# A gated attention layer with routed experts on one core: expert weights by DMA and by register offset, the norm on another engine, loops unrolled

## The chip, the cores and the metric

The kernel runs on one core of one Trainium2 chip. The metric is the device time of that core in microseconds, the median of three runs. TensorE multiplies matrices, VectorE, ScalarE and GpSimd work on elements, and SP (SyncE) issues most of the DMAs. Each engine takes its own instructions in order and waits on semaphores.

## The reference

Tokens x are 32 sequences of 128 tokens with 128 features, all float32. A first block adds masked attention over a context of the same size, merged by a 128x128 matrix, with a tanh gate. A second block is the part that this change concerns, a routed feed-forward with eight experts (E = 8, F = 512):

```
h = layernorm(x)
probs = softmax(h @ Wr);  e = argmax(probs);  p = max(probs)
out = x + tanh(g_ffn) * p * (gelu(h @ W1[e] + b1[e]) @ W2[e] + b2[e])
```

Each token uses one expert alone, chosen by the data.

## The kernel before

**First part.** Eight groups of four sequences go through attention, the residual, the statistics of the second layernorm, the router and the ranking of tokens by expert. Every token becomes a row of 134 numbers (x, mean, variance, 1/std, gate, token number, shift). GpSimd writes the rows of each sequence by an indirect DMA into a table in device memory that is sorted by expert, 32 scatters in all (`scatter`, L370 to L382). SP loads all inputs at the start, the three expert arrays last (L287 to L289): `w1` (W1 with b1, 516 numbers a partition for each expert), `w2` and `b2`, 2 MB, 2 MB and 0.5 MB, and writes zeros into a part of the table (L292).

**Tables.** When all counts are there, VectorE works out (L768 to L791) for each of 39 tiles of 128 rows (TILES = 4096/128 + 7) its expert number (`e_i`), the row of the table where it starts (`st_i`), and which rows to skip, and releases the semaphore `tables`.

**Tile stage.** Each tile s then passes these steps.
- SP: loads the start from SBUF into a register, waits for a free one of six `hx` buffers (the `staged` and `normed_t` of tile s-6), and issues the DMA of 128 rows (L296 to L304). It reads the first three starts before it waits for the rows (L310).
- ScalarE: normalises the rows (`norm_tile`, L507), copies the transpose out of PSUM (`turn_copy`, L514), applies gelu in four pieces with the bias column of `w1s` (`gelu`, L523).
- TensorE: transpose of tile s (`turn`, L1002), first product of tile s-1, four matmuls with the weights `w1s` (`up`, L1012), second product of tile s-2, four matmuls that stream `w2s` (`down`, L1023). A float32 matmul appears as two passes in the profile, so a product is x8. `down` of tile s waits for `tile_done` of tile s-3, whose PSUM buffer it takes.
- VectorE: copies the gate and token number (`stage`, L809), works out gate x b2 + x (L811), copies the expert's weights from the resident arrays into `w1s` and `w2s` at a register's offset (`stage_weights`, L821 and L825), and for the tile four back makes the row index (L834) and the result (`finish`, L836), which releases `tile_done`. For every six tiles it loads six expert numbers into registers (`load_experts`, L797).
- GpSimd: writes the result rows to the output by an indirect DMA (`store`, L414).

The first nine tiles stand in the code one by one, the other thirty are five turns of a loop of six tiles on SP, ScalarE, VectorE and TensorE, and GpSimd has a loop of three. At its start TensorE runs 16 matmuls to warm up (L963).

Of the kernel before, what the change touches and what calls it, by code (L numbers as in the profile page):

```python
# [21 lines left out]
P = 128  # L22
B, S, D = 32, 128, 128
E, F = 8, 512
# [40 lines left out]
def build(nc, x, ctx_n, ctx_t, mask, gates_b, wm_wr, w_1, w_2, b_2, out):  # L65
    with ExitStack() as stack:
# [16 lines left out]
        w1 = sb("w1", [P, E, F + FC])  # L83
        w2 = sb("w2", [P, E, F])
# [16 lines left out]
        t_f = sb("t_f", [P, ROWS * STEP])  # L101
# [49 lines left out]
        past = sb("past", [P, ROWS * STEP, E - 1])  # L151
        tmp_a = sb("tmp_a", [P, ROWS * STEP, E - 1])
        tmp_b = sb("tmp_b", [P, ROWS * STEP, E - 1])
        ef = sb("ef", [P, ROWS * STEP])
        prior = sb("prior", [P, ROWS * STEP])
        nsel = sb("nsel", [P, ROWS * STEP])
        nsel2 = sb("nsel2", [P, ROWS * STEP])
        k1 = sb("k1", [P, ROWS * STEP])
        k128 = sb("k128", [P, ROWS * STEP])
        stf = sb("stf", [P, ROWS * STEP])  # L160
        thr = sb("thr", [P, ROWS * STEP])
        skip = sb("skip", [P, ROWS * STEP])
        e_i = sb("e_i", [P, ROWS, EROW], I32)
        st_i = sb("st_i", [P, ROWS * STEP], I32)

        hx = [sb(f"hx{u}", [P, PW]) for u in range(STEP)]
        gp = [sb(f"gp{u}", [P, 2]) for u in range(STEP)]
        xz = [sb(f"xz{u}", [P, D]) for u in range(STEP)]
        hln = [sb(f"hln{u}", [P, D]) for u in range(UN)]
        htt = [sb(f"htt{u}", [P, P]) for u in range(UN)]  # L170
        w1s = [sb(f"w1s{u}", [P, F + FC]) for u in range(UN)]
        w2s = [sb(f"w2s{u}", [P, F]) for u in range(STEP)]
        act = [sb(f"act{u}", [P, F]) for u in range(UN)]
        oidx = [sb(f"oidx{u}", [P, 1], I32) for u in range(UN)]
        ob = [sb(f"ob{u}", [P, D]) for u in range(UN)]
# [18 lines left out]
        w_in = sem("w_in")  # L194
# [50 lines left out]
        tile_in = [sem(f"tile_in{u}") for u in range(STEP)]  # L245
        normed_t = sem("normed_t")
        w1_staged = sem("w1_staged")
        w2_staged = sem("w2_staged")
        staged = sem("staged")
# [6 lines left out]
        store_begun = sem("store_begun")  # L256
        tile_out = [sem(f"tile_out{u}") for u in range(UN)]
# [4 lines left out]

        def tile(s, i):
            return s if i is None else i * STEP + s

        def lap(s, i, slots):

            return s // slots if i is None else i * (STEP // slots) + s // slots
# [4 lines left out]
        def _(sp):  # L273
# [22 lines left out]
            def start_of(s, i=None):  # L296
                return sp.value_load(st_i[0:1, bass.ds(tile(s + LEAD, i), 1)], min_val=0, max_val=E * REGION - P)
# [12 lines left out]
            sp.wait_ge(row_out, 16 * B)  # L310
            for s in range(FIRST):
                load(s, None, starts[s] if s < UN else start_of(s))
            with sp.Fori(0, LOOPS) as i:
                for s in range(FIRST, FIRST + STEP):
                    load(s, i, start_of(s, i))

        @block.gpsimd
        def _(pool):
# [27 lines left out]
            count_up(t_f[:, :], [[1, ROWS * STEP]], -LEAD, 0)  # L346
# [73 lines left out]
            with pool.Fori(0, TILES // UN) as i:  # L420
                for u in range(UN):

                    pool.wait_ge(tile_done, i * UN + (u + 1))
                    pool.sem_inc(store_begun, 1)
                    store(i * UN + u, u)

            for u in range(UN):
                pool.wait_ge(tile_out[u], 16 * (TILES // UN))

        @block.scalar  # L430
        def _(sc):
# [69 lines left out]
            def norm_tile(s, i=None):  # L501

                sc.wait_ge(tile_in[s % STEP], lap(s, i, STEP) * 16 + 16)
                if s >= UN:
                    sc.wait_ge(t_turned, tile(s, i) - (UN - 1))
                h = hx[s % STEP]
                nc.scalar.activation(hln[s % UN][:, :], h[:, 0:D], ACT.Identity, bias=h[:, C_SHIFT:C_SHIFT + 1],  # L507
                                     scale=h[:, C_RSTD:C_RSTD + 1]).then_inc(normed_t, 1)

            def turn_copy(s, i=None):  # L510
                sc.wait_ge(t_turned, tile(s, i) + 1)
                if s >= UN:
                    sc.wait_ge(up_done, tile(s, i) - (UN - 1))
                nc.scalar.copy(htt[s % UN][:, :], ht_ps[s % 2][:, 0:P]).then_inc(t_up, 1)  # L514

            def gelu(s, i=None):
                u = s % UN
                sc.wait_ge(up_done, tile(s, i) + 1)
                if s >= UN:
# [550 lines left out]
```

## Time and profile before

| | us |
|---|---|
| median of three runs | 175.33 (174.69 to 176.45) |
| span of the profiled execution | 174.1 |
| TensorE busy in it | 136.6 (78%) |
| VectorE busy | 112.0 (64%) |
| ScalarE busy | 107.6 (62%) |
| GpSimd busy | 102.5 (59%) |

The span runs from the first to the last instruction of the profiled execution; the median of the runs lies 1.2 us above it. PE is TensorE, PEld its weight loads, DVE VectorE, ACT ScalarE, POOL GpSimd, SPq, DVEq and POOLq the instruction queues of those engines (register work, waits, DMA issues), which do not count as busy. Times in the rows are in us from the start of the span, durations in us unless marked ns. "issue" is time in which the engine waited for nothing that the profile shows.

### The profile page before, as it was taken

To read this page: it belongs to the slowest core of one execution; us is meant where nothing else is said; L and a number is where in the kernel's file an instruction comes from. 1 tells how busy PE (TensorE), PEld (TensorE's weight loads), DVE (VectorE), ACT (ScalarE), POOL (GpSimd) and SP (SyncE) were. 2 spreads that over 40 slices of the span, in tenths; PEclk is the share of its full clock that TensorE was granted. 3 is DMA by queue.
4 is the path that set the end of the run, shared out by engine and by line. 5 is a ranking of instruction groups with operands and counts; after the bars stand their busy time and mean duration, and the time that the engine had idled before them with its cause. 6 is when DMAs were issued, how large, how long until landed. Compare 5 with 4: busy or idle time off the path is not lost.

```text
span 174.1 us, 4562 instructions
## 1 busy us (share of the span) xinstructions
PE 136.6 (78%) x1082; PEld 125.9 (72%) x1082; DVE 112.0 (64%) x532; ACT 107.6 (62%) x366; POOL 102.5 (59%) x133
## 2 busy tenths in 40 slices
PE   0278999990799869721969999999999999999700
PEld 0166798980699859510359999999999999999600
DVE  1589688950967974577437739849579497595200
ACT  2177469890569441130059889888898888888300
POOL 7588864238788788877300643646737547277620
PEclk9999999997599995555699999999999999999975
DMA  3999999901111111111033231313213122100000
GB/s 85 320 406 414 432 440 429 288 8 63 35 49 47 47 46 36 63 33 63 32 79 69 79 79 50 93 46 80 87 39 90 57 62 75 43 30 30 24 0 0
DMA packets 11965, 19.36 MB, mean 111 GB/s; under 512 B 2209, under 2 KB 8868, under 8 KB 11312
## 3 DMA queue, kind: packets, MB, share of 16 engines
q1 hardware_dynamic: 9680, 14.92, 25.0%
q0 software_dynamic: 2272, 4.30, 7.0%
q8 instruction: 5, 0.08, 0.2%
q14 instruction: 8, 0.07, 0.1%
HBM read 14.36 MB, written 5.30 MB: 113 GB/s over the span
## 4 chain that ended last, share of the span: by engine, by line
PE 54%; issue 13%; POOL 11%; DVE 7%; DMA 5%; ACT 3%; SPq 1%; POOLq 0%; ACTq 0%
PE bank L1023 20%; PE bank L1012 20%; POOL table L379 9%; DMA xs<-in_x 3%; PE bank L897 3%; PE bank L1002 2%; PE bank L931 2%; PE bank L912 2%; PE bank L870 2%; PE bank L886 2%; POOL rows L368 2%; DMA table<-rows,slot 1%; DVE wms L599 1%; DMA hx<-table 1%; PE bank L921 1%
## 5 line engine op out<-in xcount | busy, mean ns | idle before, releaser
L414 POOL DMA_INDIRECT out<-ob,oidx x39 | 41.8, 1071 | 40.4 <-DVE ob L836 29.8
L523 ACT ACTIVATE act<-bank,w1s 128x128 f32<-128x128 f32 x156 | 44.5, 369 | 9.6 <-PE bank L1012 8.3
L1023 PE MATMUL bank<-w2s,act 128*128 128x128 f32 x312 | 41.4, 276 | 0.6 <-ACT act L523 0.6
L1012 PE MATMUL bank<-htt,w1s 128*128 128x128 f32 x312 | 41.2, 275 | 0.0
L379 POOL DMA_INDIRECT table<-rows,slot x32 | 31.8, 995 | 14.2 <-issue 13.9
L1023 PEld LDWEIGHTS bank<-w2s,act 128*128 128x128 f32 x312 | 38.0, 192 | 0.9 <-ACT act L523 0.9
L1012 PEld LDWEIGHTS bank<-htt,w1s 128*128 128x128 f32 x312 | 37.9, 192 | 0.0
L507 ACT ACTIVATE hln<-hx 128x128 f32<-128x128 f32 x39 | 19.8, 507 | 11.4 <-DMA hx<-table 11.4
L821 DVE COPY w1s<-w 128x516 f32 x39 | 18.0, 462 | 6.5 <-ACT act L523 3.6
L809 DVE COPY gp<-hx 128x2 f32<-128x2 f32 x39 | 6.3, 163 | 15.3 <-issue 14.1
L825 DVE COPY w2s<-w 128x512 f32 x39 | 16.2, 415 | 0.0
L836 DVE SCALAR_TENSOR_TENSOR ob<-bank,gp,xz 128x128 f32<-128x128 f32 x39 | 13.3, 342 | 3.0 <-PE bank L1023 3.0
L438 ACT ACTIVATE qn<-xs,nmr,r 128x128 f32<-128x128 f32 x32 | 13.7, 488 | 2.4 <-DVE nmr L570 2.4
L811 DVE SCALAR_TENSOR_TENSOR xz<-b,hx 128x128 f32<-128x128 f32 x39 | 13.4, 344 | 0.0
L886 PE MATMUL bank<-ct,qt 128*128 128x128 f32 x64 | 11.4, 335 | 1.1 <-ACT qt L445 1.1
L1002 PE MATMUL bank<-ident,hln 128*128 128x128 f32 x39 | 10.7, 276 | 1.6 <-ACT hln L507 1.6
L886 PEld LDWEIGHTS bank<-ct,qt 128*128 128x128 f32 x64 | 10.4, 247 | 2.0 <-issue 2.0
L453 ACT ACTIVATE prob<-bank,nmax 128x128 f32<-128x128 f32 x32 | 11.3, 370 | 0.2
L557 DVE BATCH_NORM_STATS2 st<-xs 128x6 f32<-128x128 f32 x32 | 6.9, 278 | 6.3 <-DMA xs<-in_x 6.3
L514 ACT COPY htt<-bank 128x128 f32<-128x128 f32 x39 | 10.8, 277 | 0.0
L368 POOL TENSOR_TENSOR rows<-ve,half 128x4 f32<-128x4 f32 x8 | 8.4, 1044 | 4.1 <-DVE ve L577 3.9
L912 PE MATMUL bank<-ms,cn 128*128 128x128 f32 x64 | 10.3, 313 | 0.3 <-ACT ms L462 0.3
(113 smaller groups left out, 216.2 us busy)
## 6 DMA issues: line engine op xcount, KB each, us to landing
hx<-table SPq DMA_DIRECT2D x39, 67.0 KB
w<-in_w SPq DMA_DIRECT2D x1, 2064.0 KB, 18.7
w<-in_w SPq DMA_DIRECT2D x1, 2048.0 KB, 22.2
xs<-in_x SPq DMA_DIRECT2D x1, 1024.0 KB, 7.0
ct<-in_ctx_t SPq DMA_DIRECT2D x1, 1024.0 KB, 12.3
cn<-in_ctx_n SPq DMA_DIRECT2D x1, 1024.0 KB, 14.3
out<-ob,oidx POOLq DMA_INDIRECT x39, 2.2
table<-zrow SPq DMA_DIRECT2D x1, 536.0 KB, 25.9
```

The costliest lines, as they stand in the source:

```text
L379: nc.gpsimd.indirect_dma_start(out=table, out_offset=bass.IndirectOffsetOnAxis(ap=slot[:, b:b + 1].bitcast(U32), axis=0), in_=rows[:, b, : ...
L414: nc.gpsimd.indirect_dma_start(out=out, out_offset=bass.IndirectOffsetOnAxis(ap=oidx[u][:, 0:1].bitcast(U32), axis=0), in_=ob[u][:, :], in ...
L438: nc.scalar.activation(qn[:, g % 2, D * j:D * j + D], xs[:, b, :], ACT.Identity, bias=nmr1[:, b:b + 1], scale=r1[:, b:b + 1]).then_inc(nor ...
L507: nc.scalar.activation(hln[s % UN][:, :], h[:, 0:D], ACT.Identity, bias=h[:, C_SHIFT:C_SHIFT + 1], scale=h[:, C_RSTD:C_RSTD + 1]).then_inc ...
L523: last = nc.scalar.activation(act[u][:, cs], up_ps[u][:, cs], ACT.Gelu, bias=w1s[u][:, F + c:F + c + 1])
L821: nc.vector.tensor_copy(w1s[s % UN][:, :], w1[:, bass.ds(e, 1), :].rearrange("p o f -> p (o f)")).then_inc(w1_staged, 1)
L825: nc.vector.tensor_copy(w2s[v][:, :], w2[:, bass.ds(e, 1), :].rearrange("p o f -> p (o f)")).then_inc(w2_staged, 1)
L886: last = nc.tensor.matmul(s_ps[g % 2][:, js], qt[:, g % 2, js], ct[:, G * g + j, :], start=False, stop=(j == G - 1), skip_group_check=True)
L912: last = nc.tensor.matmul(y_ps[:, js], cn[:, G * g + j, :], ms[:, g % 2, js], start=False, stop=(j == G - 1), skip_group_check=True)
L1002: nc.tensor.transpose(ht_ps[s % 2][:, 0:P], hln[s % UN][:, :], ident[:, :]).then_inc(t_turned, 1)
L1012: last = nc.tensor.matmul(up_ps[u][:, cs], w1s[u][:, cs], htt[u][:, :], start=True, stop=True)
L1023: last = nc.tensor.matmul(dn_ps[u][:, 0:D], act[u][:, cs], w2s[s % STEP][:, cs], start=(c == 0), stop=(c == FC - 1))
```

## The change

- The array `w1` is no longer resident. For every tile SP loads the expert number from `e_i` into a register and issues a DMA of that expert's 128x516 block from device memory into one of six `ws` buffers (`load_weights`), then the rows into one of eight `hx` buffers (`load_tokens`). The first three weight blocks are issued before the wait for the rows. `load_weights(s)` waits for the gelu of tile s-6, `load_tokens(s)` for `tile_done` of tile s-8.
- The copies into `w1s` and `w2s` and the copy of the gate go. TensorE reads `ws` for the first product and the resident `w2` at an offset from its own registers for the second, and loads six expert numbers for every six tiles itself, behind the second product.
- The norm goes from ScalarE to VectorE and stands ahead of the other steps: a round s of VectorE is norm s+2, for every sixth s the register load, stage s, finish s-4.
- Output buffers are six instead of three, and all loops of the tile stage are unrolled.

```diff
-STEP = 2 * UN
-LOOPS = (TILES - UN - 4) // STEP
-FIRST = TILES - STEP * LOOPS
-ROWS = -(-TILES // STEP)
-LEAD = ROWS * STEP - TILES
+ROW = 6
+ROWS = -(-TILES // ROW)
+SLOTS = ROWS * ROW
 EROW = 8
+NW = 6
+NH = 8
+NO = 6
+WIDE = F + FC
...
-            sp.dma_start(w1[:, :, :], w_1).then_inc(w_in, 16)
-            sp.dma_start(w2[:, :, :], w_2).then_inc(w_in, 16)
-            sp.dma_start(b2[:, :, :], b_2.partition_broadcast(P)).then_inc(w_in, 16)
+            sp.dma_start(w2[:, :], w_2).then_inc(w2_in, 16)
+            sp.dma_start(b2[:, :, :], b_2.partition_broadcast(P)).then_inc(b2_in, 16)
...
-            def load(s, i, start):
-                if s >= STEP:
-                    sp.wait_ge(staged, tile(s, i) - (STEP - 1))
-                    sp.wait_ge(normed_t, tile(s, i) - (STEP - 1))
-                sp.dma_start(hx[s % STEP][:, :], table[bass.ds(start, P), :]).then_inc(tile_in[s % STEP], 16)
+            def load_weights(s):
+                if s >= NW:
+                    sp.wait_ge(gelu_done, s - NW + 1)
+                e = sp.value_load(e_i[0:1, s // ROW, s % ROW:s % ROW + 1], min_val=0, max_val=E - 1)
+                sp.dma_start(ws[s % NW][:, :], w_1[bass.ds(e, 1), :, :].rearrange("o p f -> (o p) f")
+                             ).then_inc(ws_in[s % NW], 16)
+            def load_tokens(s):
+                if s >= NH:
+                    sp.wait_ge(tile_done, s - NH + 1)
+                start = sp.value_load(st_i[0:1, s:s + 1], min_val=0, max_val=E * REGION - P)
+                sp.dma_start(hx[s % NH][:, :], table[bass.ds(start, P), :]).then_inc(tile_in[s % NH], 16)
             sp.wait_ge(tables, 1)
-            starts = [start_of(s) for s in range(UN)]
+            for s in range(3):
+                load_weights(s)
             sp.wait_ge(zero_out, 16)
             sp.wait_ge(row_out, 16 * B)
-            for s in range(FIRST):
-                load(s, None, starts[s] if s < UN else start_of(s))
-            with sp.Fori(0, LOOPS) as i:
-                for s in range(FIRST, FIRST + STEP):
-                    load(s, i, start_of(s, i))
+            for s in range(3):
+                load_tokens(s)
+            for s in range(3, TILES):
+                load_weights(s)
+                load_tokens(s)
...
-            with pool.Fori(0, TILES // UN) as i:
-                for u in range(UN):
-                    pool.wait_ge(tile_done, i * UN + (u + 1))
-                    pool.sem_inc(store_begun, 1)
-                    store(i * UN + u, u)
-            for u in range(UN):
-                pool.wait_ge(tile_out[u], 16 * (TILES // UN))
+            for s in range(TILES):
+                pool.wait_ge(tile_done, s + 1)
+                store(s, s % NO)
+            for u in range(NO):
+                pool.wait_ge(tile_out[u], 16 * len(range(u, TILES, NO)))
...
-            def norm_tile(s, i=None):
-                sc.wait_ge(tile_in[s % STEP], lap(s, i, STEP) * 16 + 16)
+            def turn_copy(s):
+                sc.wait_ge(t_turned, s + 1)
                 if s >= UN:
-                    sc.wait_ge(t_turned, tile(s, i) - (UN - 1))
-                h = hx[s % STEP]
-                nc.scalar.activation(hln[s % UN][:, :], h[:, 0:D], ACT.Identity, bias=h[:, C_SHIFT:C_SHIFT + 1],
...
+            for s in range(TILES + 1):
+                if s < TILES:
+                    turn_copy(s)
                 if s >= 1:
                     gelu(s - 1)
...
-                nc.vector.tensor_copy(gp[v][:, :], hx[v][:, C_GATE:C_TOK + 1])
...
+            def norm_tile(s):
+                dve.wait_ge(tile_in[s % NH], 16 * (s // NH) + 16)
+                if s >= UN:
+                    dve.wait_ge(t_turned, s - UN + 1)
+                h = hx[s % NH]
+                nc.vector.tensor_scalar(hln[s % UN][:, :], h[:, 0:D], h[:, C_RSTD:C_RSTD + 1],
+                                        h[:, C_SHIFT:C_SHIFT + 1], ALU.mult, ALU.add).then_inc(normed_t, 1)
...
+            def stage(s):
+                h = hx[s % NH]
+                if s >= ROW:
+                    dve.wait_ge(tile_done, s - ROW + 1)
+                nc.vector.scalar_tensor_tensor(xz[s % ROW][:, :],
+                                               b2[:, bass.ds(experts[s % ROW], 1), :].rearrange("p o f -> p (o f)"),
+                                               h[:, C_GATE:C_GATE + 1], h[:, 0:D], ALU.mult,
                                                ALU.add).then_inc(staged, 1)
...
-            def stage_weights(s, i=None):
-                v = s % STEP
-                e = experts[(s + LEAD) % STEP]
-                if s >= UN:
-                    dve.wait_ge(gelu_done, tile(s, i) - (UN - 1))
-                nc.vector.tensor_copy(w1s[s % UN][:, :],
-                                      w1[:, bass.ds(e, 1), :].rearrange("p o f -> p (o f)")).then_inc(w1_staged, 1)
-                if s >= STEP:
-                    dve.wait_ge(dn_done, tile(s, i) - (STEP - 1))
-                nc.vector.tensor_copy(w2s[v][:, :],
-                                      w2[:, bass.ds(e, 1), :].rearrange("p o f -> p (o f)")).then_inc(w2_staged, 1)
...
+            def finish(s):
+                u = s % NO
+                h = hx[s % NH]
+                if s >= NO:
+                    dve.wait_ge(tile_out[u], 16 * (s // NO))
+                nc.vector.tensor_tensor(oidx[u][:, :], h[:, C_TOK:C_TOK + 1], skip[:, s:s + 1], ALU.add)
+                dve.wait_ge(staged, s + 1)
+                dve.wait_ge(dn_done, s + 1)
+                nc.vector.scalar_tensor_tensor(ob[u][:, :], dn_ps[s % UN][:, 0:D], h[:, C_GATE:C_GATE + 1],
+                                               xz[s % ROW][:, :], ALU.mult, ALU.add).then_inc(tile_done, 1)
             dve.wait_ge(tables, 1)
-            dve.wait_ge(w_in, 48)
-            load_experts(0)
-            for s in range(UN):
-                stage_weights(s)
-            for s in range(FIRST):
-                if s and (s + LEAD) % STEP == 0:
-                    load_experts((s + LEAD) // STEP)
-                stage(s)
-                if s >= UN:
-                    stage_weights(s)
+            dve.wait_ge(b2_in, 16)
+            norm_tile(0)
+            norm_tile(1)
+            for s in range(TILES + 4):
+                if s + 2 < TILES:
+                    norm_tile(s + 2)
+                if s < TILES:
+                    if s % ROW == 0:
+                        load_experts(s // ROW)
+                    stage(s)
                 if s >= 4:
                     finish(s - 4)
...
+            experts = []
+            def load_experts(row):
+                _, values = nc.values_load_multi_w_load_instructions(
+                    e_i[0:1, row, 0:ROW], engines=(mybir.EngineType.PE,), min_val=0, max_val=E - 1)
+                experts.extend(values)
...
-                    last = nc.tensor.matmul(up_ps[u][:, cs], w1s[u][:, cs], htt[u][:, :], start=True, stop=True)
+                    last = nc.tensor.matmul(up_ps[u][:, cs], ws[s % NW][:, cs], htt[u][:, :], start=True, stop=True)
...
-                    last = nc.tensor.matmul(dn_ps[u][:, 0:D], act[u][:, cs], w2s[s % STEP][:, cs], start=(c == 0),
+                    last = nc.tensor.matmul(dn_ps[u][:, 0:D], act[u][:, cs],
+                                            w2[:, bass.ds(experts[s] * F + P * c, P)], start=(c == 0),
...
+            load_experts(0)
+            pe.wait_ge(w2_in, 16)
+            for s in range(TILES + 2):
+                if s < TILES:
+                    turn(s)
+                if 1 <= s < TILES + 1:
                     up(s - 1)
                 if s >= 2:
                     down(s - 2)
-            with pe.Fori(0, LOOPS) as i:
-                for s in range(FIRST, FIRST + STEP):
-                    turn(s, i)
-                    up(s - 1, i)
-                    down(s - 2, i)
-            up(TILES - 1)
-            down(TILES - 2)
-            down(TILES - 1)
+                    if s % ROW == ROW - 1 and s < TILES:
+                        load_experts((s + 1) // ROW)
...
-        "w_1": np.concatenate([lay(L0_ffn_W1, 1, 0, 2), lay(np.asarray(L0_ffn_b1).reshape(E, FC, P), 2, 0, 1)], axis=2),
-        "w_2": lay(np.asarray(L0_ffn_W2).reshape(E, FC, P, D), 2, 0, 1, 3).reshape(P, E, F),
+        "w_1": np.concatenate([lay(L0_ffn_W1), lay(np.asarray(L0_ffn_b1).reshape(E, FC, P), 0, 2, 1)], axis=2),
+        "w_2": lay(np.asarray(L0_ffn_W2).reshape(E, FC, P, D), 2, 0, 1, 3).reshape(P, E * F),
```

## Rows read from the trace of the kernel before

**Rows 1.** The page's forty slices: TensorE's busy tenths, and GB/s of all DMAs.
```profile
PE   0278999990799869721969999999999999999700
...
GB/s 85 320 406 414 432 440 429 288 8 63 35 49 47 47 46 36 63 33 63 32 79 69 79 79 50 93 46 80 87 39 90 57 62 75 43 30 30 24 0 0
```

**Rows 2.** Busy time, 100 to 160 us: PE, PEld, DVE, ACT, POOL, PEclk, DMA share, GB/s.
```profile
100.00:160.00 60.00, 60.00 (x541) 60.00 (x539) 44.67 (x189) 52.90 (x191) 34.19 (x33) 1.00 0.22 62
```

**Rows 3.** Chain that ended last, in order of time, tile stage: start, us, what.
```profile
98.71 0.89 PE bank L1012 x8
99.61 0.89 PE bank L1023 x8
100.61 0.89 PE bank L1012 x8
```

**Rows 4.** The same chain where the tile stage begins.
```profile
85.89 0.02 SPq L310
...
86.64 2.00 DMA hx<-table
```

**Rows 5.** Groups of instructions by line: engine, what, count, busy us, mean ns, idle before.
```profile
L507 ACT ACTIVATE hln<-hx 128x128 f32<-128x128 f32 x39 | 19.8, 507 | 11.4 <-DMA hx<-table 11.4
L821 DVE COPY w1s<-w 128x516 f32 x39 | 18.0, 462 | 6.5 <-ACT act L523 3.6 <-issue 3.0
L811 DVE SCALAR_TENSOR_TENSOR xz<-b,hx 128x128 f32<-128x128 f32 x39 | 13.4, 344 | 0.0
L836 DVE SCALAR_TENSOR_TENSOR ob<-bank,gp,xz 128x128 f32<-128x128 f32 x39 | 13.3, 342 | 3.0 <-PE bank L1023 3.0
L834 DVE TENSOR_TENSOR oidx<-gp,skip 128x1 int32<-128x1 f32 x39 | 5.9, 150 | 1.8 <-DMA out<-ob,oidx 1.8
L705 DVE TENSOR_SCALAR wmg<-wm_wr_sb,tg 128x128 f32<-128x128 f32 x1 | 0.3, 283 | 0.0
```

**Rows 6.** SP's lines, two stretches: ns min/median/max, first and last start.
```profile
L297 SPq TENSOR_LOAD <-st_i x4: 266/270/277, 87.5 to 90.8; - x4
...
L304 SPq DMA_DIRECT2D hx<-table x4: 333/333/333, 88.3 to 91.6; - x4
...
L304 SPq DMA_DIRECT2D hx<-table x4: 333/333/333, 98.5 to 102.4; - x4
```

**Rows 7.** DMA issues: what, count, size, median us to landing.
```profile
w<-in_w SPq DMA_DIRECT2D x1, 2064.0 KB, 18.7
```

**Rows 8.** VectorE's queue by line, register work: ns min/median/max, first and last start.
```profile
L797 DVEq TENSOR_LOAD <-e_i x7: 805/812/1065, 82.0 to 147.2; - x7
...
L821 DVEq FUSED_REGOPS  x39: 57/57/71, 84.8 to 157.7; - x39
```

**Rows 9.** Instructions in order of time, around one register load: start, us, what, idle before.
```profile
103.51 1.14 ACT L523 ACTIVATE act<-bank,w1s 128x128 f32<-128x128 f32 x4 [0.30 <-PE bank L1012]
...
104.51 0.17 DVE L809 COPY gp<-hx 128x2 f32<-128x2 f32 x1 [2.45 <-issue]
...
105.02 0.97 PEld L1023 LDWEIGHTS bank<-w2s,act 128*128 128x128 f32 x8
```

**Rows 10.** The end: last result in the timeline, and GpSimd's drain by line.
```profile
164.49 0.35 DVE L836 SCALAR_TENSOR_TENSOR ob<-bank,gp,xz 128x128 f32<-128x128 f32 x1 [1.08 <-PE bank L1023]
...
L66 POOLq DRAIN  x1: 5874/5874/5874, 168.0 to 168.0; - x1
```

**Rows 11.** The first scatter in the chain, and the zeros among the DMA issues.
```profile
31.37 5.81 issue
...
table<-zrow SPq DMA_DIRECT2D x1, 536.0 KB, 25.9
```

**Rows 12.** Busy time in three stretches before the tiles, columns as in rows 2.
```profile
38.80:44.60 5.80, 0.00 (x0) 0.00 (x0) 0.87 (x7) 0.83 (x3) 4.78 (x5) 0.70 0.14 47
41.10:47.90 6.80, 3.24 (x18) 2.85 (x19) 4.03 (x24) 2.36 (x6) 5.38 (x7) 0.50 0.14 43
47.90:65.00 17.10, 15.00 (x142) 13.88 (x142) 13.32 (x66) 11.02 (x39) 14.02 (x15) 1.00 0.14 45
```

More of the change, by code:

```diff
@@ L193, in build @@
         small_in = sem("small_in")
-        w_in = sem("w_in")
+        b2_in = sem("b2_in")
+        w2_in = sem("w2_in")
+        ws_in = [sem(f"ws_in{u}") for u in range(NW)]
         zero_out = sem("zero_out")
@@ L244, in build @@
         tables = sem("tables")
-        tile_in = [sem(f"tile_in{u}") for u in range(STEP)]
+        staged = sem("staged")
+        tile_in = [sem(f"tile_in{u}") for u in range(NH)]
         normed_t = sem("normed_t")
-        w1_staged = sem("w1_staged")
-        w2_staged = sem("w2_staged")
-        staged = sem("staged")
         t_turned = sem("t_turned")
@@ L255, in build @@
         tile_done = sem("tile_done")
-        store_begun = sem("store_begun")
-        tile_out = [sem(f"tile_out{u}") for u in range(UN)]
+        tile_out = [sem(f"tile_out{u}") for u in range(NO)]
         def load_of(g):
             return next(i for i, (a, b) in enumerate(LOADS) if a <= g < b)
[L263 to L268, printed above, removed]
         block = stack.enter_context(nc.Block())
@@ L523, in gelu @@
                     last = nc.scalar.activation(act[u][:, cs], up_ps[u][:, cs], ACT.Gelu,
-                                                bias=w1s[u][:, F + c:F + c + 1])
+                                                bias=ws[s % NW][:, F + c:F + c + 1])
                 last.then_inc(gelu_done, 1)
-            norm_tile(0)
-            for s in range(FIRST - 1):
-                norm_tile(s + 1)
-                turn_copy(s)
+            for s in range(TILES + 1):
+                if s < TILES:
+                    turn_copy(s)
                 if s >= 1:
                     gelu(s - 1)
-            with sc.Fori(0, LOOPS) as i:
-                for s in range(FIRST - 1, FIRST - 1 + STEP):
-                    norm_tile(s + 1, i)
-                    turn_copy(s, i)
-                    gelu(s - 1, i)
-            turn_copy(TILES - 1)
-            gelu(TILES - 2)
-            gelu(TILES - 1)
         @block.vector
@@ L850, in _ @@
+            dve.wait_ge(tables, 1)
+            dve.wait_ge(b2_in, 16)
[8 more added lines that the diff above has]
+                    stage(s)
                 if s >= 4:
                     finish(s - 4)
-            with dve.Fori(0, LOOPS) as i:
-                load_experts(i + (FIRST + LEAD) // STEP)
-                for s in range(FIRST, FIRST + STEP):
-                    stage(s, i)
-                    stage_weights(s, i)
-                    finish(s - 4, i)
@@ L858, in _ @@
-            for s in range(TILES - 4, TILES):
-                finish(s)
         @block.tensor
@@ L1024, in down @@
                                             stop=(c == FC - 1))
                 last.then_inc(dn_done, 1)
-            for s in range(FIRST):
-                turn(s)
-                if s >= 1:
+            load_experts(0)
[4 more added lines that the diff above has]
+                if 1 <= s < TILES + 1:
                     up(s - 1)
```

109 lines of the change are left out of this document (40 added, 69 removed).

## The prediction

> **What bounds the kernel now.** I read the forty slices first. TensorE is at nine tenths in nearly every slice from the 22nd to the 37th, and the DMA engines move under 100 GB/s there, where the load stage moved up to 440 [rows 1]. One sum over 100 to 160 us then shows TensorE busy in all 60 us at a full granted clock, VectorE in 44.7 and ScalarE in 52.9, with the DMA share at 0.22 [rows 2]. So the last half of the span, one pass per tile of 128 tokens, is TensorE's. The chain shows its beat: eight half-matmuls of the first product (0.89 us), eight of the second (0.89) and the transpose, which come again after 1.90 us [rows 3]; 39 tiles make 74 us. Seventeen array passes in 1.895 us are 0.1115 us each. Ahead of that stage GpSimd's 32 scatters set the pace up to 85.9 us, where SP's wait for the rows ends [rows 4].
>
> **The copies that go cost nothing now.** VectorE loses the two weight copies (the first 0.462 us a tile) and the small copy of the gate, and gains the norm that costs ScalarE 0.507 [rows 5]. On VectorE the norm lies between the 0.283 of the one 128x128 operation with a column as factor and the 0.344 of the bias step with two tensors [rows 5]; I take 0.34. Neither engine is the bound, so none of it shortens the beat. TensorE's array work is the same 17 passes. The loop branches that go cost TensorE nothing either: it is busy through all turns of its loop [rows 2]. GpSimd's store loses a semaphore step and its branch, off the path until the last tile. What remains is what the new order makes late.
>
> **SP's queue.** Each tile now has two DMAs from SP, each with its own register load. In the stretch of the kernel before where SP waits for nothing and the index is a constant, four register loads start between 87.5 and 90.8 us: 1.1 us for one load, bounds check, address and issue, and the DMA instruction starts 0.75 us after its register load [rows 6]. The new code is unrolled with constant indices, so I take this price for both: 2.2 us a tile, against TensorE's 1.895. Bounds: 1.0 (a check that is cheaper for the smaller value) and 1.3 (the price with a computed index, four issues from 98.5 to 102.4 [rows 6]). In the kernel before the 1.1 to 1.3 us lay under 1.895 us of TensorE, with hx up to six tiles ahead; that cover is gone. The bytes are no limit: an eighth of the 2064 KB weight array (258 KB) [rows 7], 67 KB of rows (128 of 134 numbers) and 64 KB of output in 2.2 us are 180 GB/s, where the load stage moved 440 [rows 1]. The first three weight loads start at 82.0, when the tables are done, and leave SP free by 85.5, before the rows have landed.
>
> The register load is 270 ns in the rows [rows 6]. The Trainium skill (DMA: Bandwidth & Descriptors, Latency and other measured facts) gives a floor of about 600 ns for it; by that a pair would take 0.66 us more and the time would be some 23 us later, an estimate; the trace does not bear that floor out, and I go by the row.
>
> **VectorE's register load now stops SP too.** Loading six expert numbers begins with a register load of 0.81 us, seven times in the run [rows 8], and six checks follow; in the timeline VectorE is idle for 2.45 us up to 104.51 over one of them [rows 9]. Before, hx was loaded ahead, SP waited only on stage and norm, and TensorE ran through. Now one round s of VectorE is: norm of tile s+2 (waits for hx of s+2), every sixth time the register load, stage s, finish s-4. Behind the norm's wait stands the finish, and SP's load of hx s+4 waits for that finish (eight buffers). SP comes to that load two tiles after the load of hx s+2, so 4.4 us later, and hx s+2 needs 0.75 us to its issue and 2.0 us to land [rows 4]: SP gets there 4.4 - 2.75 = 1.65 us after the landing. Without a register load the finish is done 0.1 + 0.34 + 0.34 + 0.15 + 0.34 = 1.3 us after it, and SP doesn't stop. With one, the norm runs under the load and the finish comes at 0.1 + 2.45 + 0.34 + 0.15 + 0.34 = 3.4 us (durations from [rows 5]): SP stops for 1.75 us. This happens for hx 10, 16, 22, 28 and 34: 8.75 us. The low bound is nothing (if the register load is dispatched ahead of the norm's wait), the high bound 2.45 each, 12.3.
>
> **TensorE's own register work.** Its load every sixth tile is the same six numbers. Gelu ends at 104.65 us and the second product's first weight load starts at 105.02 [rows 9]: the queue is 0.37 us ahead, and the 0.89 us of that product cover it too, so at least 1.2 us of the 2.45 shows. Each second product also works out four addresses, at 57 ns an operation on VectorE [rows 8] and about 0.1 us with what lies around it: 0 to 0.4 us a tile. Per six tiles TensorE needs 11.4 + 1.2 to 2.45 + 0 to 2.4 = 12.6 to 16.2 us; SP with its stop takes 13.2 + 1.75 = 14.95. I take the value near the middle, hidden under SP.
>
> **The sum.** SP is free at 85.9; three token loads at 1.1 end at 89.2 (the first rows are issued 0.4 us later than before, since the register load now stands behind the wait); 35 pairs to 166.2; the last weight slot and 0.75 to the issue of hx 38: 168.05. Five stops: 176.8. Landing 2.0: 178.8. Round 36 of VectorE has a register load, so finish 32, for which the second product of tile 35 waits (three PSUM buffers), is at 182.2. Then TensorE: second product 35, transpose 38, first 37, second 36, first 38, in all 33 passes, 3.7 us: 185.9. Gelu of tile 38 1.3: 187.2. Its second product 0.9 and 0.2 to drain: 188.3. Last output row block 0.35: 188.65. In the kernel before the last one ended at 164.84 (164.49 + 0.35), 9.3 us before the end, of which GpSimd's drain is 5.9 [rows 10]: 198.0 us of span, against 174.1. The median of the runs shown, 175.33, lies 1.2 us above the profiled span, so **199 us**.
>
> **Weights not loaded up front.** 2064 KB at 430 GB/s are 4.8 us less of bulk transfer. The x, mask and context loads stand ahead of it in the queue. The one place where it could show is GpSimd's first scatter, ready at 31.37 and held for 5.81 us until 37.18, with the zeros' DMA landing 25.9 us after its issue, some 37.0 [rows 11]. If the hold ends with the bulk traffic, the scatters and all behind move up by up to 4.8. But GpSimd's drain at the end, with no traffic, takes 5.87 [rows 10], the same length, so I take the hold as fixed: 0, bounds 0 and -4.8.
>
> **Clock.** It was halved from 41.1 to 47.9, with TensorE idle from 38.8 to 44.6, and stayed full from 47.9 to 65.0 with TensorE busy 15.0 of 17.1 us [rows 12]. With 1.9 of about 2.5 us busy and gaps of up to 2 us it may fall at times; at half clock a tile is 3.8 us, so each such stretch costs up to some 3 us. I count 0 and keep it for the upper end.
>
> **Rivals.**
> - *SP's issue is hidden, the register load on TensorE is the price.* For it: SP had slack before. Against: 2.2 is over 1.895. Then TensorE loses 1.25 us six times: 174.1 + 7.5 + 0.4 = 182 span, **183 us**. The Trainium skill says beside this that issuing takes a sequencer little against the DMA itself (DMA: Bandwidth & Descriptors, Issuing engines are not separate DMA queues); by that rule this rival would hold, but the row has 1.1 us of SP for a transfer of 258 KB that 430 GB/s move in 0.6.
> - *SP bounds, but VectorE's register load stops nobody.* Then five stops and the 2.1 us in round 36 fall away: 199 - 10.9 = **188 us**. For it: nothing shown; against: the 2.45 us idle.
> - *TensorE's address work is exposed.* At 16.2 us for six tiles it is the bound: 39 tiles 105 us from 89, and 12 to the end: 206 span, **207 us**.
> - *Faster.* The hold of the first scatter ends 4.8 us sooner and the tiles keep 1.9 us, because SP's two issues fit and TensorE's queue covers its register load: 175.3 - 4.8 + 0.4 = **171 us**. The point that decides is SP's pair under 1.895 us, so a slot under 0.95; no slot in the rows is. With the early scatter alone and my sum for the rest it is 194.
>
> **How the numbers follow.** My sum 0.58, the 188 case 0.15, hidden issue 0.12, exposed addresses 0.10, faster 0.05. The range runs from 186 (the 188 case with a slot a little under 1.1) to 206 (my sum with clock falls or slots of 1.2). A measurement of this kernel tells about 1% from no change, here 1.75 us: faster 0.04, same 0.04, slower 0.92.
>
> **What would show it.** Right: in the profile after, SP's DMA issues come in pairs 2.2 us apart and go on until some 21 us before the end instead of ending 27 us before it; one gap of some 1.7 us in SP every six tiles, released by VectorE's finish; TensorE waits for VectorE's norm and finish, busy about three quarters of the tile stage; VectorE idle 2.45 us at each register load; ScalarE well under its 88%. Wrong: TensorE back to back, SP's slot under 0.95 us, TensorE's idle time only behind its own register loads, or the first scatter at 32 instead of 37.4 us.

## The result, and the profile after

| | before | after |
|---|---|---|
| median of the runs, us | 175.12 (174.69 to 176.45, 4 runs) | 206.57 (204.41 to 207.85, 4 runs) |
| span of the profiled execution, us | 174.1 | 204.7 |
| TensorE busy in it, us | 136.6 | 146.4 |

The changed kernel takes 1.175 times as long, interval 1.167 to 1.184. The forecast was slower, 199 us; the median of the four runs is 7.6 us above that and 0.6 us above the upper end of the range. All ratios below are of undisturbed executions, the times beside them medians of the same (206.0 for after, the upper end of the range).

The forty slices of after, to be read against [rows 1]: TensorE's tenths in the tile stage lie between four and nine, most at six to eight, where they were nines, and the DMA traffic there is now some 95 to 185 GB/s.
```profile
PE   0585999679979723867769869877849859867900
...
PEclk9996699958995555669999969999999988999985
...
GB/s 108 327 408 423 447 272 2 54 44 41 40 40 57 47 49 41 193 94 145 180 147 118 182 162 103 159 163 108 182 163 98 145 183 118 157 156 3 49 2 0
```
The same 60 us as in [rows 2], same columns (PE, PEld, DVE, ACT, POOL, PEclk, DMA share, GB/s): every engine does less in them. TensorE is busy for 47.1 of 60 us, VectorE and ScalarE for a third and a half, and the DMA engines have 45% free. No engine that the page counts is full.
```profile
100.00:160.00 60.00, 47.09 (x380) 44.88 (x380) 20.66 (x89) 30.07 (x112) 22.68 (x23) 0.97 0.55 146
```
What is full is SP's queue. In the timeline its DMA issues alternate between rows (L298) and weights (L290), 1.10 us apart; once in this stretch 3.17 us lie between two.
```profile
103.57 0.33 SPq L298 DMA_DIRECT2D hx<-table  x1
104.73 0.33 SPq L290 DMA_DIRECT2D ws<-in_w  x1
107.90 0.33 SPq L298 DMA_DIRECT2D hx<-table  x1
109.00 0.33 SPq L290 DMA_DIRECT2D ws<-in_w  x1
```
The same moment on VectorE: the norm, then 2.33 us of idle time over the register load (the row ends in "issue", as in [rows 9]), then stage, index and finish, and the next norm. The finish of 106.82 ends at 107.16, and the hx load that had waited for it is issued at 107.90, which is one register load, check and address later. TensorE's second product waits for the same finish.
```profile
103.81 0.35 DVE L780 TENSOR_SCALAR hln<-hx 128x128 f32<-128x128 f32 x1 [1.46 <-DMA hx<-table]
...
106.48 0.35 DVE L787 SCALAR_TENSOR_TENSOR xz<-b,hx 128x128 f32<-128x128 f32 x1 [2.33 <-issue]
...
106.75 0.15 DVE L798 TENSOR_TENSOR oidx<-hx,skip 128x1 int32<-128x1 f32 x1
106.82 0.34 DVE L801 SCALAR_TENSOR_TENSOR ob<-bank,hx,xz 128x128 f32<-128x128 f32 x1
107.08 0.34 DVE L780 TENSOR_SCALAR hln<-hx 128x128 f32<-128x128 f32 x1
...
107.41 1.15 PE L986 MATMUL bank<-w,act 128*128 x8 [0.80 <-DVE ob L801]
```
SP's waits (line, waited for, us in total, times, longest): 12.2 us behind the finish L801, and little else after the row wait.
```profile
SPq L297 <- DVE ob L801: 12.2, 8, 2.3
SPq L304 <- DMA table<-rows,slot: 1.1, 1, 1.1
SPq L289 <- ACT act L505: 1.0, 3, 0.3
```
The other engines' waits: VectorE waits for rows to land, TensorE behind its own register work ("issue") and behind VectorE.
```profile
DVE hln L780 <- DMA hx<-table: 56.5, 32, 7.4
...
DVE xz L787 <- issue: 17.3, 7, 2.9
PEld bank L966 <- issue: 13.5, 7, 2.2
...
PE bank L986 <- DVE ob L801: 8.2, 11, 1.8
```
The end, against [rows 10]: the norm of tile 38 at 184.85, over the last register load the finish of tile 32 at 187.84 and with it TensorE at 188.44; the last result ends at 195.66, the span 9.0 us later.
```profile
184.85 0.35 DVE L780 TENSOR_SCALAR hln<-hx 128x128 f32<-128x128 f32 x1 [1.59 <-DMA hx<-table]
...
187.50 0.35 DVE L787 SCALAR_TENSOR_TENSOR xz<-b,hx 128x128 f32<-128x128 f32 x1 [2.31 <-issue]
187.77 0.15 DVE L798 TENSOR_TENSOR oidx<-hx,skip 128x1 int32<-128x1 f32 x1
187.84 0.35 DVE L801 SCALAR_TENSOR_TENSOR ob<-bank,hx,xz 128x128 f32<-128x128 f32 x1
...
188.44 1.15 PE L986 MATMUL bank<-w,act 128*128 x8 [1.15 <-DVE ob L801]
...
195.31 0.35 DVE L801 SCALAR_TENSOR_TENSOR ob<-bank,hx,xz 128x128 f32<-128x128 f32 x1 [1.51 <-PE bank L986]
```
The first scatter: GpSimd's last step before it ends at 32.33, the scatter starts at 34.79, a hold of 2.45 us.
```profile
31.31 1.02 POOL L362 TENSOR_TENSOR rows<-ve,half 128x4 f32<-128x4 f32 x1 [2.93 <-DVE ve L550]
34.79 1.32 POOL L373 DMA_INDIRECT table<-rows,slot  x1 [2.45 <-issue]
```
The same row of the timeline of before, where the chain of [rows 11] has 5.81 for it:
```profile
37.44 1.27 POOL L379 DMA_INDIRECT table<-rows,slot  x1 [5.42 <-issue]
```

### The profile page after: what moved, and what is told of

The parts are those of the page before. It is cut to its first block and busy times, and to the rows that moved or that the text cites. A ratio compares the mean times of both kernels' runs of the same rounds, so it can differ in the third digit from the quotient of the medians.

```text
span 204.7 us, 4408 instructions
## 1 busy us (share of the span) xinstructions
PE 146.4 (72%) x1077; PEld 132.9 (65%) x1082; DVE 92.9 (45%) x453; ACT 95.2 (47%) x327; POOL 99.6 (49%) x133
## 5 line engine op out<-in xcount | busy, mean ns | idle before, releaser
L505 ACT ACTIVATE act<-bank,ws 128x128 f32<-128x128 f32 x156 | 44.6, 368 | 26.6 <-PE bank L976 26.6
L986 PE MATMUL bank<-w,act 128*128 x312 | 43.8, 285 | 10.0 <-DVE ob L801 8.2
L986 PEld LDWEIGHTS bank<-w,act 128*128 128x128 f32 x312 | 39.3, 198 | 12.6 <-issue 12.6
L976 PE MATMUL bank<-htt,ws 128*128 128x128 f32 x312 | 44.8, 290 | 0.0
L976 PEld LDWEIGHTS bank<-htt,ws 128*128 128x128 f32 x312 | 41.1, 205 | 0.0
L780 DVE TENSOR_SCALAR hln<-hx 128x128 f32<-128x128 f32 x39 | 13.5, 345 | 56.6 <-DMA hx<-table 56.5
L787 DVE SCALAR_TENSOR_TENSOR xz<-b,hx 128x128 f32<-128x128 f32 x39 | 13.5, 347 | 17.3 <-issue 17.3
L966 PEld LDWEIGHTS bank<-ident,hln 128*128 128x128 f32 x39 | 5.7, 147 | 15.9 <-issue 13.5
L801 DVE SCALAR_TENSOR_TENSOR ob<-bank,hx,xz 128x128 f32<-128x128 f32 x39 | 13.5, 346 | 4.6 <-PE bank L986 4.6
L854 PE MATMUL bank<-wms,prob 128*128 128x128 f32 x64 | 11.4, 335 | 1.8 <-DVE wms L572 1.8
L854 PEld LDWEIGHTS bank<-wms,prob 128*128 128x128 f32 x64 | 10.3, 244 | 2.3 <-DVE wms L572 2.3
L888 PEld LDWEIGHTS bank<-wr_c,xt 128*128 128x128 f32 x64 | 10.0, 239 | 1.1 <-ACT xt L459 1.1
## 6 DMA issues: line engine op xcount, KB each, us to landing
cn<-in_ctx_n SPq DMA_DIRECT2D x1, 1024.0 KB, 13.1
```

The source lines that it names most:

```text
L505: last = nc.scalar.activation(act[u][:, cs], up_ps[u][:, cs], ACT.Gelu, bias=ws[s % NW][:, F + c:F + c + 1])
L780: nc.vector.tensor_scalar(hln[s % UN][:, :], h[:, 0:D], h[:, C_RSTD:C_RSTD + 1], h[:, C_SHIFT:C_SHIFT + 1], ALU.mult, ALU.add).then_inc(no ...
L787: nc.vector.scalar_tensor_tensor(xz[s % ROW][:, :], b2[:, bass.ds(experts[s % ROW], 1), :].rearrange("p o f -> p (o f)"), h[:, C_GATE:C_GA ...
L801: nc.vector.scalar_tensor_tensor(ob[u][:, :], dn_ps[s % UN][:, 0:D], h[:, C_GATE:C_GATE + 1], xz[s % ROW][:, :], ALU.mult, ALU.add).then_i ...
L854: last = nc.tensor.matmul(m_ps[:, js], prob[:, g % 2, js], wms[:, g % 2, js], start=True, stop=True)
L966: nc.tensor.transpose(ht_ps[s % 2][:, 0:P], hln[s % UN][:, :], ident[:, :]).then_inc(t_turned, 1)
```

## The experiments

Theory A is the prediction's: SP's queue paces the tiles, and VectorE's register load stops SP behind the finish. Rival P: TensorE's register loads and addresses are the price. Rival D (later B): the weight transfers are. Four kernels came first, each the kernel after with one part undone.

| run | edit | ratio to before | us |
|---|---|---|---|
| after | | 1.175 (1.167 to 1.184) | 206.0 |
| e1 | 16 hx buffers | 1.129 (1.121 to 1.136) | 197.4 |
| e2 | no register load on VectorE | 1.126 (1.117 to 1.134) | 198.0 |
| e3 | no register load on TensorE | 1.167 (1.155 to 1.178) | 203.3 |
| e4 | norm back on ScalarE | 1.093 (1.085 to 1.102) | 191.3 |
| c4 | after, SP's loads unchecked | 1.120 (1.115 to 1.125) | 194.0 |
| c1 | e4, SP's loads unchecked | 1.075 (1.071 to 1.078) | 187.7 |
| d3 | e4, TensorE's and VectorE's loads unchecked, TensorE's ahead | 1.080 (1.072 to 1.087) | 188.8 |
| c2 | c1 and d3 together | 1.000 (0.996 to 1.004) | 175.0 |
| c3 | c2, second weights and bias loaded later | 1.002 (0.999 to 1.004) | 175.1 |
| d1 | c3, earlier register loads, longer warm-up | 0.991 (0.987 to 0.994) | 173.2 |
| b1 | the kernel before, weights and bias loaded later | 0.985 (0.980 to 0.989) | 172.5 |

**e1, sixteen hx buffers.** The hx load of tile s waits for the finish of s-16 instead of s-8.
```diff
-NH = 8
+NH = 16
```


> Changed kernel with 16 hx buffers instead of 8. Theory A (SP's queue is the chain: 2.2 us for each pair of loads, and five stops of 2.07 to 2.30 us in which its load of hx s+4 waits for VectorE's finish of tile s-4 behind VectorE's register load): SP then waits for nothing, the five stops (10.9 us) go, 206.6 - 10.9 = 196 us, and SP's issues keep 2.2 us throughout. Rival P (TensorE's own seven register loads, 2.0 us idle each, and its clock falls are what the time is made of): no change, 206. Rival D (the bytes of the weight blocks hold the DMA engines): 206 or a little more, as more is in flight.

197.4 us, 9 us less. SP's waits hold no line for the finish any more:
```profile
SPq L289 <- ACT act L505: 3.6, 7, 1.2
SPq L304 <- DMA table<-rows,slot: 1.5, 1, 1.5
```
So the stops were what the finish released; five of them made 10.65 us (worked out below), and 9 went.

**e2, no register load on VectorE.** The bias row is chosen by a constant; the choice by expert is left out.
```diff
-                    if s % ROW == 0:
-                        load_experts(s // ROW)
...
-                                               b2[:, bass.ds(experts[s % ROW], 1), :].rearrange("p o f -> p (o f)"),
+                                               b2[:, s // 5, :],
```


> Changed kernel in which VectorE takes b2 of a fixed expert for each tile (tile number over 5) and so loads no registers; this leaves out the choice of the b2 row. Theory A: no stop of SP (10.9 us) and no 2.5 us delay of the finish in round 36: 206.6 - 13.4 = 193 us. Rival P: 206, as TensorE's queue is untouched. Rival D: 206.

198.0 us: far from the 206 of P and D, and still 5 us over A's number. Taking the load away and taking away what it blocks (e1) give the same. In its profile, of an execution of 199.2 us, 14.0 us lie between the issue of hx 38 and the last result, where after has 13.1, so the 2.5 us that A took off round 36 did not go there. What makes up the 5 us stays open beyond that.

**e3, no register load on TensorE.** The second product reads a constant offset; the choice of second weights is left out.
```diff
-            load_experts(0)
...
-                                            w2[:, bass.ds(experts[s] * F + P * c, P)], start=(c == 0),
+                                            w2[:, s // 5 * F + P * c:s // 5 * F + P * c + P], start=(c == 0),
...
-                    if s % ROW == ROW - 1 and s < TILES:
-                        load_experts((s + 1) // ROW)
```


> Changed kernel in which TensorE streams w2 of a fixed expert for each tile (tile number over 5) and loads no registers and works out no addresses; this leaves out the choice of the second weight array. Theory A: TensorE's loads lie under SP's chain, its idle time only changes its name: 205 to 207 us. Rival P: seven idle stretches of 2.0 us and the clock falls behind them go: 192 us or less.

203.3 us, and its interval overlaps that of after. Rival P falls as the cause, though PE's idle time behind "issue" looked like one: while SP is late, TensorE's own stall lies under SP's.

**e4, norm back on ScalarE**, in the order of the kernel before (one tile ahead of the turn), with VectorE's stage waiting for the rows itself.
```diff
-                nc.vector.tensor_scalar(hln[s % UN][:, :], h[:, 0:D], h[:, C_RSTD:C_RSTD + 1],
-                                        h[:, C_SHIFT:C_SHIFT + 1], ALU.mult, ALU.add).then_inc(normed_t, 1)
+                nc.scalar.activation(hln[s % UN][:, :], h[:, 0:D], ACT.Identity, bias=h[:, C_SHIFT:C_SHIFT + 1],
+                                     scale=h[:, C_RSTD:C_RSTD + 1]).then_inc(normed_t, 1)
```


> Changed kernel with the norm back on ScalarE, in the order of the kernel before; VectorE waits for hx s at stage s, no longer for hx s+2. Theory A: the finish of tile s-4 hangs on the landing of hx s instead of hx s+2, 4.4 us earlier for SP, more than the 2.3 us stops: no stops, and VectorE's register load of round 36 begins 4.4 us sooner, so 206.6 - 10.9 - 2.5 = 193 us, though ScalarE has 0.51 us more a tile (1.9 of 2.2 us). Rival P: 206. If the place of the norm were free, as the share of busy time suggests: 206.

191.3 us. The stops are gone (0.9 us of waits behind the finish), because the finish no longer stands behind the landing of a later tile. So half of the loss is the place of the norm in VectorE's order; the rest, 16 us, is SP's pace and whatever is as slow.

**c4 and c1, SP's register loads without the bounds check**, in the kernel after (c4) and in e4 (c1). Only the check goes; the numbers are the same. The load of the row's start changes in the same way.
```diff
-                e = sp.value_load(e_i[0:1, s // ROW, s % ROW:s % ROW + 1], min_val=0, max_val=E - 1)
+                e = nc.values_load(e_i[0:1, s // ROW, s % ROW:s % ROW + 1], engines=(mybir.EngineType.SP,), min_val=0,
+                                   max_val=E - 1, skip_runtime_bounds_check_because="a count of comparisons")
```


> The kernel after, with SP's two register loads of a tile made without the bounds check. Theory A (SP's queue paces the tiles, plus stops behind VectorE's finish): a slot of some 0.8 us, pairs of some 1.65, so between the stops the pace is no longer SP's, but hx s+4 is asked for sooner after hx s+2, the stops of SP grow, and the time falls only to some 195 us (190 to 200). Rival B (the weight transfers themselves, their bytes or landings, pace the tiles): pairs stay 2.2 us apart, 206.

> e4 (norm back on ScalarE) with SP's register loads made without the bounds check. Theory A: no stops, pairs of 1.65 us that TensorE no longer waits for; then TensorE's own register loads and address work bound the tile stage, some 12.5 to 13.5 us for six tiles: 182 us (179 to 186). Rival B (transfers pace): pairs of 2.2 us and 191 as in e4. If TensorE's register work is free: 176.

c4: 194.0 us, as A said, and the stops grew to fill what the slots gave back, from 12.2 to 20.6 us:
```profile
SPq L298 <- DVE ob L803: 20.6, 15, 2.7
```
c1: its issues lie 0.8 us apart where nothing holds them:
```profile
86.67 0.33 SPq L291 DMA_DIRECT2D ws<-in_w  x1
87.47 0.33 SPq L300 DMA_DIRECT2D hx<-table  x1
88.30 0.33 SPq L291 DMA_DIRECT2D ws<-in_w  x1
```
So the pairs are not set by the transfers, and c2 below keeps up a tile in 1.9 us with the same ones: B falls. The rule of the Trainium skill that the prediction weighed (DMA: Bandwidth & Descriptors, Issuing engines are not separate DMA queues) is that issuing is usually small against the DMA itself; here the issue, 1.1 us with its register load and check, set the pace of DMAs that land in 2.7.

But c1 took 187.7 us where 182 was expected. SP now waits 14.3 us for gelu, so it runs ahead; TensorE's transposes show why that gives little (timeline, PE L967 alone):
```profile
112.92 0.30 PE L967 MATMUL bank<-ident,hln 128*128 128x128 f32 x1 [1.70 <-issue]
...
126.19 0.30 PE L967 MATMUL bank<-ident,hln 128*128 128x128 f32 x1 [1.65 <-ACT hln L499]
...
128.18 0.27 PE L967 MATMUL bank<-ident,hln 128*128 128x128 f32 x1
...
130.08 0.27 PE L967 MATMUL bank<-ident,hln 128*128 128x128 f32 x1
...
139.50 0.30 PE L967 MATMUL bank<-ident,hln 128*128 128x128 f32 x1 [1.68 <-issue]
```
What stands in that gap is TensorE's own queue: its register load from 123.5 us and six checks up to 126.0 (ns min/median/max, first and last start). The normalised rows that the second of these transposes names as its releaser were written from 124.7 on, in 0.51 us, and so were there before the last check.
```profile
L958 PEldq SEQ_ASSERT  x6: 18/18/18, 124.6 to 126.0; - x6
L958 PEldq TENSOR_LOAD <-e_i x1: 820/820/820, 123.5 to 123.5; - x1
```
A tile is 1.9 us, and once in six TensorE stands for 1.65 to 1.7 us: 13.3 us for six tiles (126.19 less 112.92). SP's six pairs in e4 were 6 x 2.2 = 13.2 us. Two queues were equally slow, one behind the other's back. My 182 had taken 12.5 to 13.5 for the six, which holds 13.3, but 182 fits its lower end: 13.3 instead of 12.5 is 5.2 us more over 39 tiles, nearly all of the 5.7 that were missing.

**d3, c2 and c3: the other half, and both halves.** d3 is e4 with the checks of TensorE's and VectorE's loads gone and all of TensorE's 39 numbers loaded before its first tile; SP keeps its checks. c2 is that and c1. c3 also loads the second weights and the bias behind the statistics of the first rows.
```diff
-            load_experts(0)
+            for row in range(ROWS):
+                load_experts(row)
...
-                    if s % ROW == ROW - 1 and s < TILES:
-                        load_experts((s + 1) // ROW)
```


> e4 (norm back on ScalarE) with TensorE's and VectorE's expert numbers loaded without checks, TensorE's all before its first tile; SP keeps its checks. Theory A (SP's queue paces e4): pairs stay 2.2 us apart to hx 38, so the time stays at 190 us (188.5 to 191.5); c1, which takes the checks from SP alone, gained more. Rival P (TensorE's register loads paced e4): 182 or less.

> c3 without its late loads: second weights and bias stand again where the kernel after has them. Theory A: both parts of the register work had to go (SP's slot and TensorE's loads), and 175.5 us (174.5 to 177) as c3; the late loads of c3 gave nothing, since with the first weight array gone the zeros land by some 31.5 us anyway and the first scatter is then held for 2.5 to 3 us only. If the late loads did count as in b1: 177.5.

> e4 with no bounds checks on the registers that SP, VectorE and TensorE load, TensorE's 39 expert numbers loaded before its first tile, and the second weights and the bias loaded behind the statistics of the first rows. Theory A and its follow-up (what is left above the kernel before is register work, on SP and then on TensorE): TensorE at 1.9 to 2.0 us a tile, and the earlier tables count: 172 us (169 to 176), so at or under the kernel before. If the address work of the second product is still exposed (0.4 us a tile): 182 or more.

SP's half alone gains 3.6 us of e4's 191.3, TensorE's and VectorE's alone 2.5, both together 16.3. The same 60 us in c2:
```profile
100.00:160.00 60.00, 60.00 (x541) 60.00 (x540) 23.45 (x93) 52.65 (x191) 31.16 (x32) 1.00 0.73 193
```
TensorE is full again as in [rows 2], while VectorE has 23.5 us of work instead of 44.7, and the time is the time before: the copies that the change took away were worth nothing, since VectorE was no bound. Neither engine's share of d3 was tried alone; that TensorE's load is the one that counts is read from c1's gap above. The addresses of the second product are in c2 as in after, and TensorE doesn't idle: they cost nothing. c3's late loads gave nothing, as c2's expectation said; c3's own 172 missed by 3 us.

**b1, the kernel before with its weights and bias loaded late** (behind the zeros, and behind the statistics of the first rows).
```diff
-            sp.dma_start(w1[:, :, :], w_1).then_inc(w_in, 16)
-            sp.dma_start(w2[:, :, :], w_2).then_inc(w_in, 16)
-            sp.dma_start(b2[:, :, :], b_2.partition_broadcast(P)).then_inc(w_in, 16)
...
+            sp.wait_ge(rstd2, 3)
+            sp.dma_start(w1[:, :, :], w_1).then_inc(w_in, 16)
+            sp.dma_start(w2[:, :, :], w_2).then_inc(w_in, 16)
+            sp.dma_start(b2[:, :, :], b_2.partition_broadcast(P)).then_inc(w_in, 16)
```


> The kernel before, with one edit: the loads of the two weight arrays and of the bias stand behind the zeros' DMA on SP and behind a wait for the statistics of the first rows, so they no longer run ahead of GpSimd's first scatter; the same bytes are moved. Theory H (the first scatter is held by the bulk traffic of the load stage): it starts near 33 instead of 37.4 us, the tile stage starts 1.5 to 3 us sooner, and the time is 172 to 174 us. Rival F (the hold has a fixed length, as the prediction took): first scatter at 37.4, time 175 us.

172.5 us, 1.5% under the kernel before, with the same bytes. The first scatter of b1:
```profile
31.45 1.02 POOL L368 TENSOR_TENSOR rows<-ve,half 128x4 f32<-128x4 f32 x1 [3.38 <-DVE ve L577]
35.14 1.27 POOL L379 DMA_INDIRECT table<-rows,slot  x1 [2.67 <-issue]
```
It is held for 2.67 us, not 5.42 (the same idle time in the timeline of before), and starts 2.3 us sooner than there. F falls; H is right in kind, but its 33 us were too low, as some 2.5 us of the hold stay without the traffic: after, b1 and c3 have 2.45, 2.67 and 2.45. The edit also puts the zeros ahead of the weights, so they land at 25.9 instead of 37.0 us; b1 does not part the two. What GpSimd does in the hold these runs don't show.

**d1, the start of c3's tile stage.** SP loads the first three row numbers ahead of its wait; the warm-up has 22 passes.
```diff
-WARM_UP = 16
+WARM_UP = 22
...
+            starts = [start_of(s) for s in range(3)]
             sp.wait_ge(zero_out, 16)
```


> c3 with two edits at the start of the tile stage: SP loads the first three row numbers ahead of its wait for the rows, as the kernel before does, and TensorE's warm-up is 22 passes long instead of 16, so that it stands idle for less than 1 us ahead of the first transpose instead of 2.7. Theory: hx 0 is issued 0.8 us sooner, and the half clock from 89.2 to 92.6 us (1.7 us of TensorE work) goes: 173 us (171.5 to 174), the same as b1. If neither is on the path: 175.3 as c3.

173.2 us, 1% under the kernel before; the intervals of d1 and b1 overlap. Its twelve times spread widely, from 172.6 to 177.5 us. From 88 to 92 us the granted clock (the third number from the end) was 0.65 in c3, where TensorE had stood idle for 2.7 us ahead of the first transpose. This is c3:
```profile
88.00:92.00 4.00, 4.00 (x25) 4.00 (x25) 0.77 (x3) 3.49 (x13) 0.00 (x0) 0.65 0.78 199
```
And this is d1, where it had stood for 0.64 us:
```profile
88.00:92.00 4.00, 3.69 (x34) 3.50 (x33) 1.27 (x6) 3.78 (x16) 0.96 (x1) 1.00 0.74 189
```
The two edits were not tried apart. The fastest kernel here is b1: the old tile stage, with the weights loaded when nobody is in their way.

## Why the prediction was right, and where it was not

By its steps, from the issue of the first rows to the end:

- **The copies that go cost nothing: right.** c2 shows it with VectorE at half its work.
- **SP's slot, 1.1 us: right.** The rows of after are 1.09 to 1.10. The register load takes 270 ns in them, as in [rows 6], so the floor of some 600 ns in the Trainium skill (DMA: Bandwidth & Descriptors, Latency and other measured facts) is not borne out for one number:
```profile
L289 SPq TENSOR_LOAD <-e_i x39: 262/270/483, 80.1 to 180.8; - x39
...
L298 SPq DMA_DIRECT2D hx<-table x39: 332/333/1062, 85.5 to 182.6; - x39
```
- **The stop behind VectorE's finish: right in kind, place and count, too small.** There are five: SP's issues lie 3.11 to 3.35 us apart there instead of 1.10, so 2.0 to 2.3 us each and 10.65 us together instead of 8.75. The finish came 3.35 us after the norm could start (103.81 to 107.16), as worked out; but SP got there at 105.06, 1.25 us after it instead of 1.65, since rows land 2.3 us after their issue with the weight traffic beside them, not 2.0:
```profile
ws<-in_w SPq DMA_DIRECT2D x39, 258.0 KB, 2.7
hx<-table SPq DMA_DIRECT2D x39, 67.0 KB, 2.3
```
- **SP as an even clock: missed.** From the first issue of rows to the last I had 90.15 us (86.65 to 176.8) and the trace has 97.0 (85.5 to 182.6, the row of L298 above). 1.9 of the 6.9 us are the stops' size. The other 5.0 are slots that took longer, a term that I had put at nothing: an issue of up to 1062 ns instead of 333 in that row, small waits, and a gap as between the last two of these, 1.50 us instead of 1.09:
```profile
88.81 0.33 SPq L290 DMA_DIRECT2D ws<-in_w  x1
89.89 0.33 SPq L298 DMA_DIRECT2D hx<-table  x1
91.39 0.34 SPq L290 DMA_DIRECT2D ws<-in_w  x1
```
- **TensorE's register work hidden under SP: right, and a near thing.** I had 12.6 to 16.2 us for six tiles; c1 has 13.3, SP 13.2 without its stops. The address part of the range was nothing.
- **Weights not loaded up front, 0 with the hold fixed: missed.** The hold fell from 5.42 to 2.45 us, the scatter started 2.65 us sooner (37.44, 34.79), and the first rows were issued 1.1 us before my 86.65. GpSimd's drain at the end of after is 5.87 us again while the hold has halved, so their equal length was a coincidence; b1 shows that the hold depends on when the bulk loads run.
- **Landing, round 36, the last tiles: nearly.** hx 38 to the last result 13.1 us, where I had 11.85 (176.8 to 188.65); the end behind it 9.0 instead of 9.3.
- **Clock, counted 0: a small miss.** It fell three times in the tile stage to its lower level (1.2 GHz) for 3.4 us each, the first time as in the row below, after TensorE had been busy for 1.4 of the 3 us from 85 on. At half clock 3.4 us do the work of 1.7, so this is at most 5 us, and nothing where SP was the later one.
```profile
88.96:92.36 3.40, 3.40 (x17) 3.40 (x18) 0.34 (x1) 1.54 (x6) 0.00 (x0) 0.50 0.41 109
```

Together: 198.0 of forecast span, less 1.1 for the earlier start, 6.9 more for SP, 1.2 more for the last tiles, less 0.3 at the end: 204.7, the span. The time lay 2.4 us over the span (207.14 for this execution), where I had added 1.2. That 1.2 set the median of before against the span of one execution; in the later rounds, run by run, before lies 1.8 to 2.0 us over its own spans (175.14 and 173.3). So this term was too small by some 0.7 us, and the 0.5 us by which after has more stays open. Of the rivals, *hidden issue* and *exposed addresses* fell with c1, c2 and e3. *Register load on VectorE stops nobody* fell with e1 and e4; e4 is that case made real, and came out at 191 where I had priced it at 188. *Faster* fell with the slot of 1.09; its early scatter came in part.

## What to carry to other kernels

When data that was resident is loaded per tile, price the queue that issues the loads before the bytes: here each issue with an index from memory was 1.1 us of SP, and two of them were more than the tile's arithmetic. Put no step that frees a buffer behind a wait for a later tile's data, and take register loads off in-order queues in the middle of a stream: load them all beforehand, without checks that the data makes needless. When removing one suspect gives little, remove it together with the next: two queues at 13.2 and 13.3 us for six tiles each hid the other, and only both together gave 16 us.

## What the runs showed of the hardware beyond that

- SP stalls in its unrolled code at even distances. In e4 a pair takes 12 of SP's instructions, in c3, without the checks, 8. The gaps of 0.34 to 0.41 us in which SP waits for nothing stand 128 instructions apart in both (four in e4, from 89.8 to 162.0 us; three in c3, from 92.7 to 153.3). One of c3's lies between the last two of these, 1.22 us apart instead of 0.81:
```profile
91.12 0.33 SPq L300 DMA_DIRECT2D hx<-table  x1
91.99 0.34 SPq L291 DMA_DIRECT2D ws<-in_w  x1
93.21 0.34 SPq L300 DMA_DIRECT2D hx<-table  x1
```
The profile lists transfers of instructions as DMA queues of their own. In the trace of after one of 8 KB starts 0.6 to 1.0 us behind the end of each of its four stalls; in c3 one starts at 92.9, 0.1 us before SP goes on from the first. Where these stand does not show that the stalls are the fetch of code, and that was not tested. In after they are 1.4 of the 5.0 us.
- The bounds check is 0.28 us of SP's 1.09 us slot (0.81 in c1). Over a load of six numbers VectorE stands for 2.3 to 2.9 us in after and TensorE for up to 2.2. The load itself is 0.87 us on VectorE and 0.83 on TensorE (medians), the six checks 1.2 (183 and 23 ns each) and 1.0 (146 and 18).
- GpSimd's first scatter was held longer the later the zeros landed, the last bulk transfer of SP's queue ahead of it: 2.4 to 2.7 us in the five runs where they had landed before GpSimd was ready (after, b1, c3, d1, d3), 2.8 to 3.3 in the seven where they landed 0.4 to 2.1 us behind that, 5.4 in the kernel before, where it was 5.0.
